# Weighing values with 64 stationary columns, and row transposes one round later, in a two-attention decoder layer

### What does this kernel compute?

```python
x = _layernorm(x + _attn(x, x, x, sa_wq, ..., True), ln1_g, ln1_b)
x = _layernorm(x + _attn(x, encoder_output, encoder_output, ca_wq, ..., False), ln2_g, ln2_b)
x = _layernorm(x + _moe(x, router_w, router_b, e_w1, e_b1, e_w2, e_b2), ln3_g, ln3_b)
...
scores = jnp.einsum('bqhd,bkhd->bhqk', Q, Kp) / jnp.sqrt(jnp.float32(HD))
...
a = jax.nn.softmax(scores, axis=-1)
o = jnp.einsum('bhqk,bkhd->bqhd', a, V).reshape(Bq, Sq, Dm)
return o @ wo + bo
```

### What does the change do?

Each weighing matmul takes the tokens of both units of a sequence as its 64 stationary columns and fills 64 partitions. For this the copies of the transposed numerators are laid out by sequence, then unit, then token, and the copy of the transposed mix puts the tokens back in the units' order. In the first attention the early keys serve both units and the late keys add to the second unit's rows alone. The row transposes of the pairs turned in odd rounds up to 13 move to the next even round, behind the transposes of the mix, and into the upper half of `dve_ps`; the projection moves to its lower half. The waits follow: the queries no longer wait for the row transposes' reader, the copy of the mix waits for the row transposes, and the projection waits for the reader of the transposed rows. Router logits of tile 8 move from round 14 to 15.

```diff
+        def turn_bank(t):
+            return dve_ps[:, 2 * P:4 * P] if t < UNITS - 1 else act_ps[:, 0:2 * P]
...
-        ROUTED = {14: (8,), 15: (9, 10, 11)}
+        ROUTED = {15: (8, 9, 10, 11)}
...
             def mix_copy(t):
                 p = projected(t)
                 if p is not None:
                     act.wait_ge(mixT_ready, p + 1)
+                    if t < UNITS and p >= 1:
+                        act.wait_ge(xnT_ready, p)
...
-                    nc.scalar.copy(mixedT[:].rearrange("p l t -> p (l t)"), dve_ps[:, 0:2 * P]).then_inc(mixT_copied, 1)
+                    nc.scalar.copy(mixedT[:].rearrange("p l (b s) -> p l b s", b=PB),
+                                   dve_ps[:, 0:2 * P].rearrange("p (b l s) -> p b l s" ...
...
             def project(t):
                     pe.wait_ge(mixT_copied, p + 1)
+                    if t < UNITS and p >= 1:
+                        pe.wait_ge(yT_ready, p)
...
-                        mm = nc.tensor.matmul(dve_ps[:, (2 + l) * D:(3 + l) * D], mixedT[:, l, :], ...
+                        mm = nc.tensor.matmul(dve_ps[:, l * D:(l + 1) * D], mixedT[:, l, :], ...
...
             def xn_transpose(t):
                     pe.wait_ge(xn_ready, 2 * (p + 1))
-                    if t + 1 < UNITS:
-                        pe.wait_ge(q_used, t + 2)
...
-                        mm = nc.tensor.transpose(act_ps[:, l * P:(l + 1) * P], xn[:, l, :], ident[:])
+                        mm = nc.tensor.transpose(turn_bank(t)[:, l * P:(l + 1) * P], xn[:, l, :], ident[:])
...
             def weigh(t):
                 if a == 0:
                     for g in range(GROUPS):
+                        for first in range(0, PB, 2):
+                            for b in (first, first + 1):
+                                nc.tensor.matmul(o[both(b), b // 2 * GROUPS + g], early_keysT[:, g, b].rearrange("p l s -> p (l s)"),
+                                                 vals[:, PB * q + b, g], start=True, stop=False, skip_group_check=True)
+                            for b in (first, first + 1):
+                                mm = nc.tensor.matmul(o[late(b), b // 2 * GROUPS + g], late_keysT[:, g, rows(b)],
+                                                      vals[:, PB * q + b, GROUPS + g], start=False, stop=True, skip_group_check=True)
+                else:
+                    for hp in range(HP):
                         for b in range(PB):
-                            nc.tensor.matmul(o[rows(b), g], early_keysT[:, g, 0, rows(b)], vals[:, PB * q + b, g],
-                                             start=True, stop=True, skip_group_check=True)
-                    for g in range(GROUPS):
-                        for b in range(PB):
-                            nc.tensor.matmul(o[rows(b), GROUPS + g], early_keysT[:, g, 1, rows(b)], vals[:, PB * q + b, g],
-                                             start=True, stop=False, skip_group_check=True)
-                        for b in range(PB):
-                            mm = nc.tensor.matmul(o[rows(b), GROUPS + g], late_keysT[:, g, rows(b)],
-                                                  vals[:, PB * q + b, GROUPS + g], start=False, stop=True, skip_group_check=True)
-                else:
-                    for l in range(2):
-                        for hp in range(HP):
-                            for b in range(PB):
-                                mm = nc.tensor.matmul(o[rows(b), l * HP + hp], pairT[:, hp, l, rows(b)],
-                                                      vals[:, PB * q + b, hp, 0:PW], start=True, stop=True, skip_group_check=True)
+                            mm = nc.tensor.matmul(o[both(b), b // 2 * HP + hp], pairT[:, hp, b].rearrange("p l s -> p (l s)"),
+                                                  vals[:, PB * q + b, hp, 0:PW], start=True, stop=True, skip_group_check=True)
...
             def queries(t):
-                if turned_count(t) > 0:
-                    pe.wait_ge(yT_ready, turned_count(t))
...
             for t in range(UNITS):
                 scores(t)
                 mix_transpose(t)
+                if t % 2 == 0:
+                    xn_transpose(t - 1)
...
-                if t < UNITS - 1:
-                    xn_transpose(t)
```

More of the change, by code:

```diff
@@ L129, in build_decoder_layer @@
         probsT_flat = probsT[:].rearrange("p s w -> p (s w)")
-        early_keysT = probsT_flat[:, 0:SW].rearrange("p (g l t) -> p g l t", g=GROUPS, l=2)
+        early_keysT = probsT_flat[:, 0:SW].rearrange("p (g b l s) -> p g b l s", g=GROUPS, b=PB, l=2)
         late_keysT = probsT_flat[:, SW:SW + SW // 2].rearrange("p (g t) -> p g t", g=GROUPS)
-        pairT = probsT_flat.rearrange("p (n l t) -> p n l t", n=HP, l=2)
+        pairT = probsT_flat.rearrange("p (n b l s) -> p n b l s", n=HP, b=PB, l=2)
         rsum = sb("rsum", [P, 2 * HEADS])
@@ L280, in turned @@
             return p if t % 2 == 1 and 0 <= p < PAIRS else None
-        def turned_count(t):
-            return max(0, (t - 4) // 2)
         def early_values(n, j, kh):
@@ L508, in yT_copy @@
                         act.wait_ge(lnp_in, 16 * 6)
-                    nc.scalar.activation(yT[:, n, 2 * q * P:(2 * q + 2) * P], act_ps[:, 0:2 * P], ACT.Identity,
+                    nc.scalar.activation(yT[:, n, 2 * q * P:(2 * q + 2) * P], turn_bank(t), ACT.Identity,
                                          bias=col[f"b{n}"][:], scale=col[f"g{n}"][:]).then_inc(yT_ready, 1)
@@ L515, in mix_copy @@
                     act.wait_ge(mixT_ready, p + 1)
+                    if t < UNITS and p >= 1:
+                        act.wait_ge(xnT_ready, p)
                     if p >= 1:
                         act.wait_ge(proj_ready, p)
-                    nc.scalar.copy(mixedT[:].rearrange("p l t -> p (l t)"), dve_ps[:, 0:2 * P]).then_inc(mixT_copied, 1)
+                    nc.scalar.copy(mixedT[:].rearrange("p l (b s) -> p l b s", b=PB),
+                                   dve_ps[:, 0:2 * P].rearrange("p (b l s) -> p l b s", l=2, s=HK)).then_inc(mixT_copied, 1)
             def queries(t):
@@ L535, in probsT_copy @@
                         if a == 1:
-                            dst = pairT[:, half * 4:half * 4 + 4, l, :]
+                            dst = pairT[:, half * 4:half * 4 + 4, :, l, :]
                         else:
-                            dst = late_keysT if half else early_keysT[:, :, l, :]
-                        nc.scalar.copy(dst, probsT_ps[:, half, :].rearrange("p (n t) -> p n t", t=P)).then_inc(probsT_copied, 1)
+                            dst = late_keysT.rearrange("p g (b s) -> p g b s", b=PB) if half else early_keysT[:, :, :, l, :]
+                        nc.scalar.copy(dst, probsT_ps[:, half, :].rearrange("p (n b s) -> p n b s", n=GROUPS, b=PB)).then_inc(probsT_copied, 1)
             def side_stage(t):
@@ L583, in _ @@
                     mix_copy(t)
+                    if t % 2 == 0:
+                        yT_copy(t - 1)
                     side_stage(t)
@@ L598, in _ @@
                     exponentials(t)
-                    yT_copy(t)
                     probsT_copy(t)
@@ L806, in project @@
                     pe.wait_ge(mixT_copied, p + 1)
+                    if t < UNITS and p >= 1:
+                        pe.wait_ge(yT_ready, p)
                     pe.wait_ge(w_in[p // LPAIRS, "o"], 16)
                     for l in range(2):
-                        mm = nc.tensor.matmul(dve_ps[:, (2 + l) * D:(3 + l) * D], mixedT[:, l, :], wqkvo[p // LPAIRS, "o"][:],
+                        mm = nc.tensor.matmul(dve_ps[:, l * D:(l + 1) * D], mixedT[:, l, :], wqkvo[p // LPAIRS, "o"][:],
                                               start=True, stop=True)
@@ L850, in rows, with both, late @@
                     return slice(b * HK, (b + 1) * HK)
+                def both(b):
+                    return slice(b % 2 * SEQ, (b % 2 + 1) * SEQ)
+                def late(b):
+                    return slice(b % 2 * SEQ + HK, (b % 2 + 1) * SEQ)
                 if a == 0:
                     for g in range(GROUPS):
-                        for b in range(PB):
-                            nc.tensor.matmul(o[rows(b), g], early_keysT[:, g, 0, rows(b)], vals[:, PB * q + b, g],
-                                             start=True, stop=True, skip_group_check=True)
@@ L1098, in residual @@
                         dve.wait_ge(res_ready, q + 1)
-                    nc.vector.tensor_tensor(summed[:], dve_ps[:, 2 * D:4 * D].rearrange("p (l d) -> p l d", l=2),
+                    nc.vector.tensor_tensor(summed[:], dve_ps[:, 0:2 * D].rearrange("p (l d) -> p l d", l=2),
                                             res[:, n, 2 * q:2 * q + 2, :], ALU.add).then_inc(summed_ready, 1)
```

### What did one profiled run look like?

The page is one execution under the profiler, slowest core; times in us unless marked ns, Lnnn a source line. Parts: engine busy times, 40 slices in busy tenths (PEclk is TensorE's granted clock), DMA queues, the critical chain, the costliest instruction groups (busy, mean ns, idle before and its releaser), DMA issues.

```text
span 188.1 us, 5314 instructions
## 1 busy us (share of the span) xinstructions
PE 165.8 (88%) x2038; PEld 125.0 (66%) x2038; DVE 145.0 (77%) x288; ACT 132.1 (70%) x245; POOL 93.3 (50%) x126
## 2 busy tenths in 40 slices
PE   7998987999889799589999999967999999999810
PEld 2755654667556558578788878845888888888800
DVE  5886784678795867636997999799969998666890
ACT  3549775678869697668798958648897888889000
POOL 6499985595988545767449859910001100000020
PEclk9999997899999999969999999999999999999995
DMA  4464451403240300031305800000084010000001
GB/s 104 115 185 116 116 152 30 125 21 78 80 119 27 88 3 3 3 83 32 112 5 190 261 0 0 0 0 3 17 281 153 0 48 12 0 0 0 2 0 56
DMA packets 16312, 12.33 MB, mean 66 GB/s; under 512 B 2920, under 2 KB 12944, under 8 KB 16288
## 3 DMA queue, kind: packets, MB, share of 16 engines
q1 hardware_dynamic: 14672, 11.28, 20.4%
q10 hardware_dynamic: 1616, 0.72, 1.4%
HBM read 10.91 MB, written 0.56 MB: 61 GB/s over the span
## 4 chain that ended last, share of the span: by engine, by line
PE 60%; DVE 17%; issue 8%; POOL 7%; ACT 4%; DMA 1%; DVEq 0%; ACTq 0%; POOLq 0%
PE probsT_ps L984 12%; PE scores_ps L785 6%; PE scores_ps L963 6%; PE scores_ps L962 6%; PE scores_ps L961 6%; PE dve_ps L984 4%; PE probsT_ps L899 4%; DVE h_lo L1236 3%; POOL r_buf L1532 3%; POOL xn L1509 3%; PE dve_ps L868 2%; DVE probsT L1248 2%; DVE probsT L1251 2%; PE dve_ps L809 2%; PE scores_ps L682 2%
## 5 line engine op out<-in xcount | busy, mean ns | idle before, releaser
L624 ACT ACTIVATE probs<-scores_ps,bias_cols 128x512 f32<-128x512 f32 x64 | 44.1, 694 | 14.8 <-PE scores_ps L963 12.9
L1236 DVE TENSOR_TENSOR h_lo<-probs,h_hi 128x512 fp32r<-128x512 f32 x64 | 44.1, 727 | 12.1 <-ACT h_hi L616 11.9
L616 ACT CAST h_hi<-probs 128x512 fp32r<-128x512 f32 x64 | 38.0, 622 | 0.0
L1549 POOL TENSOR_TENSOR rstd<-ve,neg_half 128x2 f32<-128x2 f32 (+1 forms) x3 | 2.8, 925 | 56.7 <-DVE ve L1275 56.7
L961 PE MATMUL scores_ps<-y2T_hi,w_hi 128*128 128x512 f32 (+1 forms) x66 | 26.6, 404 | 0.0
L963 PE MATMUL scores_ps<-y2T_hi,w_lo 128*128 128x512 f32 (+1 forms) x66 | 26.1, 395 | 0.0
L962 PE MATMUL scores_ps<-y2T_lo,w_hi 128*128 128x512 f32 (+1 forms) x66 | 26.0, 393 | 0.0
L1118 DVE TENSOR_REDUCE top<-scores_ps 128x16 f32<-128x1024 f32 (+1 forms) x16 | 17.4, 1087 | 10.1 <-PE scores_ps L785 8.4
L984 PE MATMUL probsT_ps<-h_hi,w_hi 128*128 128x512 f32 (+1 forms) x48 | 18.5, 385 | 2.2 <-DVE h_lo L1236 2.2
L984 PE MATMUL probsT_ps<-h_lo,w_hi 128*128 128x512 f32 (+1 forms) x48 | 18.0, 375 | 0.0
L984 PE MATMUL probsT_ps<-h_hi,w_lo 128*128 128x512 f32 (+1 forms) x48 | 17.9, 374 | 0.0
(11 more groups left out here) (177 smaller groups left out, 342.7 us busy)
## 6 DMA issues: line engine op xcount, KB each, us to landing
vals<-gates_dram SPq DMA_DIRECT2D x16, 256.0 KB, 5.1
raw_sb<-in_L_xattn_e_w SPq DMA_DIRECT2D x8, 256.0 KB, 3.0
x_sb<-in_L_xattn_e_w SPq DMA_DIRECT2D x8, 256.0 KB, 2.8
res<-in_x SPq DMA_DIRECT2D x8, 64.0 KB
ctx_sb<-in_ctx ACTq DMA_DIRECT2D x2, 256.0 KB, 6.5
spread<-keysT SPq DMA_DIRECT2D x32, 16.0 KB
out<-x_sb SPq DMA_DIRECT2D x8, 64.0 KB
x_sb<-in_x SPq DMA_DIRECT2D x1, 256.0 KB, 3.3
```

What stands on the lines that cost most here:

```text
L616: nc.scalar.copy(h_hi[:, n % (2 * FC), :], h_raw[:, n % 4, :]).then_inc(h_hi_ready, 1)
L624: nc.scalar.activation(h_raw[:, n % 4, :], up_bank(n), ACT.Gelu, bias=bias_cols[:, i:i + 1]).then_inc(gelu_ready, 1)
L1236: nc.vector.tensor_tensor(h_lo[:, slot, :], h_raw[:, n % 4, :], h_hi[:, slot, :].bitcast(F32), ALU.subtract).then_inc(h_lo_ready, 1)
```

### What were the times without the change?

| what | value |
| --- | --- |
| time, median of 3 runs (lowest to highest) | 188.27 us (187.97 to 188.64) |
| profiled execution, its time and its span | 189.86 us, 188.1 us |
| TensorE (PE) busy, share of the span | 165.8 us, 88% |
| VectorE (DVE) busy | 145.0 us, 77% |
| ScalarE (ACT) busy | 132.1 us, 70% |
| GpSimd (POOL) busy | 93.3 us, 50% |
| chain that ended last: PE, DVE, "issue", POOL, ACT | 60%, 17%, 8%, 7%, 4% |

### What happened to the run time?

The kernel now needs 3.4% more time.

The kernel became slower: 193.91 us (median of 4 runs, 193.18 to 195.47) beside 188.12 us of the kernel before, a ratio of 1.0336 with a 95% interval of 1.0237 to 1.0434. The profiled execution took 194.54 us, with a span of 192.8 us.

The account below looks back on a forecast made before the run. A chain through projection, normalization, row transposes and scores was taken to bound the attention rounds, with TensorE close to full. Gains of 3 + 2.5 + 1 less about 1.2 us, 5.3 off 188.27, gave 183.0 us, range 180.3 to 186.8.

Parts of the forecast that it names:

- weighing gets 3 us cheaper: In both attentions' weighing, fewer matmul instructions save 0.5 us per pair in the second, 0.3 in the first: about 3 us.
- The waits without a releaser: In weighing, TensorE's waits of 2.1 and 3.3 us, read as instruction supply; about half, 2.5 us, should go.
- a clock that a shorter wait gives back: After the last such wait TensorE's clock is 0.85; a shorter wait may return up to 1 us.
- The later row transposes: In the attention rounds, transposing one round later removes TensorE's 1.9 us GpSimd wait and closes the loop sooner; 1 us counted.
- new waits in the mix's bank: In the bank of the transposed mix, new waits take back about 1.2 us of the gain.
- The other side: Slower, chance 0.10: two matmuls abreast, not four; weighing gains nothing, supply waits move, new waits cost about 1 us; 189.2 us.

### Why was the prediction wrong?

**The outcome.** Forecast were 183.0 us (180.3 to 186.8), faster with a chance of 0.84; measured 193.91 us against 188.12, slower by a ratio of 1.0336.

**The main cause: turns between two widths in the first attention's weighing.** There two matmuls with 64 stationary columns (early keys, both units) and two with 32 (late keys, second unit) follow each other in turn. Every four records start 0.19 to 0.24 us behind the four ahead of them, and a pair's weighing takes 3.45 us instead of 0.97. With the same matmuls sorted, all of 64 columns ahead of all of 32, it took 1.70 us, and the kernel 187.21 us. With one width throughout, in the order of the change, it took 1.99 us, and the kernel 187.92 us. So the turns cost 1.75 us a pair, 7.0 us in the four pairs. A weighing has 15 turns inside it and the sorted one keeps one, which makes 0.125 us a turn. Sorting alone took the kernel from 193.91 to 187.21 us. The Trainium skill names such a cost, without a figure, in "TensorEngine Tiling (Array Packing)", section "Key Properties": a change of the tiling mode, not just of the tile, drains TensorE. The trace agrees: in the profile after the weight loads of the next width did not begin before the matmuls of that width (both at 38.67 us in one weighing), and the start lay 0.24 us behind the group of the other width, against 0.12 us in the kernel of one width, where the loads began 0.03 us ahead of their matmuls (17.94 and 17.97).

**The failed step, weighing gets 3 us cheaper.** The prediction took the number of instructions as the price, since it read the records as shorter than 20 ns each, halved them, and so saved 0.5 us a pair in the second attention and 0.3 in the first. (The one row that it had for the first attention gives 25 ns, 3.2 us for 128 records, because that row overlaps others; the timeline gives 10.) It put the turns between widths at nothing, and it did not ask what set the 10 ns. In the kernel before four 32-column matmuls follow each other into four different quarters of the output partitions: 96 records in 0.97 us. With 64 columns there are only two halves to go around: 64 records of the second attention took 1.97 us, 31 ns each, against 128 in 1.20 us, 9 ns each. In the sorted kernel 32 records with 32 columns, but only into two of the four quarters, took 0.64 us, 20 ns each. By these rows two places in place of four double the time of a narrow record, and the doubled width adds half of that again. The second attention's mean weight load grew from 109 to 138 ns. Without the turns (the sorted kernel keeps one a weighing), the weighing is thus 0.73 us a pair slower in the first attention and 0.77 in the second, 6.0 us of TensorE's time in all, not 3 us faster. The count mixed two units: for a pair of the first attention the prediction spoke of 96 matmuls going to 64, which are records (48 matmuls go to 32), for the second of matmuls, 64 to 32. The shares that it saved, a third and a half, are right all the same. The price, not the count, decided.

**The waits without a releaser: they went, and more than forecast.** In the weighing of the kernel before TensorE stood still for 5.4 us in waits for which the profile names no releaser. The prediction read them as the instruction supply and expected half of them to go. All went: with 1654 records instead of 2038 TensorE's timeline shows none of them, and the instruction queue brought 13 packets instead of 16. With the narrow weighing put back in both attentions 7.2 us of them returned, with the second attention's alone 2.2 us. The traces speak for the supply. In each of the eight such waits of the three kernels that have them, that queue had begun a packet 2.2 to 2.6 us before TensorE went on: at 27.2, 61.8 and 78.1 us in the kernel before, where TensorE went on at 29.41, 64.37 and 80.34. But packets also came where TensorE did not wait, in the kernel after all of them, and that the wait is for the packet is what I take from it; no run changed the supply alone. The prediction also allowed up to 1 us for a clock that a shorter wait gives back: the end of the attentions had 1.00 in place of 0.85, but a stretch from 47 to 58 us fell to 0.84.

**The later row transposes: right on the wait, wrong on the gain.** The prediction counted 1 us for transposing the normalized rows a round later: TensorE no longer waits for GpSimd's normalization (1.9 us), and the loop closes sooner. Those 1.9 us of waits are gone. But with the weighing of before and only the transposes moved, the kernel took 189.05 us, a ratio of 0.9987 (0.9928 to 1.0047) to the kernel before, so the 1 us did not show. That kernel's trace had 7.2 us of waits without a releaser where that of before had 5.4, which may have taken it back; one trace of each does not show it. The 1.2 us that the prediction set aside for new waits in the mix's bank came from no row, and TensorE does not show them: in the kernel after it stood idle for 0.0 us ahead of the moved transposes and 0.1 us ahead of the projection.

**The sum by these measurements.** 7.0 us for the turns and 6.0 for the width, less 5.4 of supply waits and 1.9 of waits for GpSimd, make 5.7; the medians lie 5.8 apart. That is closer than it deserves. The two profiled spans, from which the terms are read, lie 4.7 apart; the sum leaves the clock out; and not all of it lies on the path: narrowing the second attention alone saved 1.1 us over a stretch in which its weighings were 2.3 us shorter, and lost 2.2 us to one wait without a releaser. What width costs and supply gives in the second attention alone stays open, since that kernel also ran at a lower clock. What the runs show is the first attention's turns: without them, with everything else of the change in place, the kernel is as fast as the kernel before (ratio 0.9989, 0.9949 to 1.0029).

**The other side was named, with the wrong size.** The prediction's way to slower was that only two matmuls fit side by side where four did, so that weighing gains nothing, with 189.2 us. Its mechanism is what the sorted and the one-width kernels show, yet at 187.21 and 187.92 us they are no slower than before. The turns, which the diff shows in plain sight, stood in neither case.

### What carries over to other kernels?

Count what small matmuls cost by the places that they can go side by side, not by their number: here a record took 9 ns with 32 columns into four quarters and 31 ns with 64 columns into two halves, so that half as many records took longer. Keep matmuls of one width together; if two widths must mix, sort them, since each turn cost 0.125 us, and settle first that the sums still add up in that order: in the sorted kernel here they did not. Fewer instructions can still pay: with 1654 records instead of 2038 the waits without a releaser were gone, so weigh those waits against the slower matmuls.

### What did the runs show of the hardware?

A turn between 64 and 32 stationary columns cost 0.125 us, four times the 31 ns that a record with 64 columns took by itself. A 64-column record took as long with 18 moving columns (31 ns) as with 36 (1.99 us for 64 records, 31 ns), so the moving side was not what set it.

In all eight waits of TensorE of 1.0 to 2.5 us without a releaser in the attentions of three kernels, a packet of the instruction queue had begun 2.2 to 2.6 us before TensorE went on.

The trace of the kernel after showed a fall of TensorE's clock to the lower of its levels (1.2 of 2.4 GHz) during the fourth weighing with turns, at about 51 us: eight transposes took 1.71 us behind it, 0.87 elsewhere, and the stretch's granted clock was 0.84. What TensorE had done before it was 3.57 us of weighing with turns, busy all the time in the profile; the three such weighings ahead of it brought no fall, the clock was 1.00 from 15 to 47 us. The kernel with sorted matmuls had a clock of 1.00 from 18 to 90 us.
